# Around the third 7-product set: relu outputs and down weights ahead of its high parts, router terms and the last LoRA lot ahead of its low parts

**Profiler page.** The page is one execution under the profiler, slowest core; times in us unless marked ns, Lnnn a source line. Parts: engine busy times, 40 slices in busy tenths (PEclk is TensorE's granted clock), DMA queues, the critical chain, the costliest instruction groups (busy, mean ns, idle before and its releaser), DMA issues.

```text
span 265.6 us, 3631 instructions
## 1 busy us (share of the span) xinstructions
PE 260.6 (98%) x1153; PEld 212.2 (80%) x1153; DVE 174.5 (66%) x287; ACT 175.2 (66%) x280; POOL 165.7 (62%) x199
## 2 busy tenths in 40 slices
PE   8999999999999999999999999999999999999995
PEld 3778888887788878888888888888888888888884
DVE  0883777375997946667595767557866566665665
ACT  2757464547726379888986887677677776775650
POOL 2177998958857978798529999466366366331100
PEclk9999999999999999999999999999999999999999
DMA  5996120201032022202201122203112106000004
GB/s 189 370 335 228 42 79 0 84 1 39 0 118 84 8 71 80 81 1 79 83 0 50 32 79 79 80 0 81 42 40 79 64 18 199 0 0 0 2 1 158
DMA packets 11139, 19.76 MB, mean 74 GB/s; under 512 B 2000, under 2 KB 2256, under 8 KB 10992
## 3 DMA queue, kind: packets, MB, share of 16 engines
q1 hardware_dynamic: 10544, 18.61, 21.7%
q10 hardware_dynamic: 576, 0.92, 1.0%
HBM read 17.43 MB, written 2.10 MB: 74 GB/s over the span
## 4 chain that ended last, share of the span: by engine, by line
PE 94%; POOL 3%; issue 1%; DVE 1%; POOLq 0%; DVEq 0%
PE out_ps L761 16%; PE out_ps L762 16%; PE out_ps L765 16%; PE hid_ps L761 14%; PE hid_ps L762 14%; PE hid_ps L765 14%; PE hid_ps L962 2%; POOL up_lo L413 1%; PE hid_ps L801 1%; PE out_ps L891 1%; PE hid_ps L805 1%; PE hid_ps L809 1%; PE hid_ps L903 1%; POOL lora_st L244 1%; PE hid_ps L913 1%
## 5 line engine op out<-in xcount | busy, mean ns | idle before, releaser
L413 POOL TENSOR_TENSOR up_lo<-up_raw,up_hi 128x512 fp32r<-128x512 f32 x42 | 54.8, 1323 | 33.9 <-ACT up_hi L578 33.7
L765 PE MATMUL out_ps<-hid_hi,down_lo 128*128 128x512 f32 x190 | 74.1, 390 | 0.5 <-POOL down_lo L419 0.5
L761 PE MATMUL out_ps<-hid_hi,down_hi 128*128 128x512 f32 x190 | 74.1, 390 | 0.0
L762 PE MATMUL out_ps<-hid_lo,down_hi 128*128 128x512 f32 x190 | 74.0, 389 | 0.0
L761 PE MATMUL hid_ps<-act_hi,up_hi 128*128 128x512 f32 x165 | 64.6, 391 | 0.0
L762 PE MATMUL hid_ps<-act_lo,up_hi 128*128 128x512 f32 x165 | 64.3, 390 | 0.0
L765 PE MATMUL hid_ps<-act_hi,up_lo 128*128 128x512 f32 x165 | 64.2, 389 | 0.0
L610 ACT ACTIVATE hid_ps<-hid_ps,bias_sb 128x512 f32<-128x512 f32 x64 | 42.2, 659 | 28.8 <-DVE hid_ps L1083 17.7
L1057 DVE SCALAR_TENSOR_TENSOR hid_lo<-hid_ps,mix,hid_hi 128x512 fp32r<-128x512 f32 x64 | 47.8, 747 | 20.2 <-ACT hid_hi L624 19.7
L419 POOL TENSOR_TENSOR down_lo<-down_raw,down_hi 128x512 fp32r<-128x512 f32 x24 | 31.9, 1330 | 35.7 <-ACT down_hi L588 35.6
L624 ACT ACTIVATE hid_hi<-hid_ps,mix 128x512 fp32r<-128x512 f32 x64 | 44.1, 690 | 5.0 <-ACT hid_ps L610 0.4
(11 more groups left out here) (98 smaller groups left out, 244.7 us busy)
## 6 DMA issues: line engine op xcount, KB each, us to landing
up_raw<-in_w SPq DMA_DIRECT2D x16, 256.0 KB, 2.8
down_raw<-in_w SPq DMA_DIRECT2D x16, 256.0 KB, 2.6
lora_raw<-in_lora SPq DMA_DIRECT2D x10, 256.0 KB, 5.5
down_raw<-in_woT SPq DMA_DIRECT2D x8, 256.0 KB, 3.7
up_raw<-in_wiT SPq DMA_DIRECT2D x7, 256.0 KB, 4.9
outT<-x_sb SPq DMA_DIRECT2D x6, 256.0 KB, 3.6
x_sb<-in_x1T SPq DMA_DIRECT2D x1, 1024.0 KB, 8.3
x_sb<-in_x0bT SPq DMA_DIRECT2D x1, 512.0 KB, 3.9
```

The source lines that it names most:

```text
L413: ins = eng.tensor_tensor(up_lo[:, n, cols], up_raw[:, n, cols], f32(up_hi[:, n, cols]), ALU.subtract)
L761: eng.matmul(out, w_h, a_h, start=start, stop=False, skip_group_check=onto)
L762: eng.matmul(out, w_h, a_l, start=False, stop=False, skip_group_check=onto)
L765: return eng.matmul(out, w_l, a_h, start=False, stop=stop, skip_group_check=onto)
```

**Starting point.**

| | before |
|---|---|
| median of 3 runs | 267.22 us |
| profiled execution, its own time | 267.42 us |
| its span | 265.6 us |
| granted TensorE clock, mean | 0.998 of full speed |
| TensorE (PE) matmul busy | 260.6 us, 98% |
| VectorE (DVE) busy | 174.5 us, 66% |
| ScalarE (ACT) busy | 175.2 us, 66% |
| GpSimd (POOL) busy | 165.7 us, 62% |
| chain that ended last | PE 94%, POOL 3%, issue 1%, DVE 1% |
| POOL L413 (`up_low`, 128x512 each) | x42, mean 1323 ns |
| POOL L419 (`down_low`, 128x512) | x24, mean 1330 ns |

**Computes.**

```python
# conditional layer, expert c = itok[b]; F = 1024, rank 16 + 16
h = relu(x @ wi.T + 2*(x @ common_wi_a.T) @ common_wi_b.T + 2*(x @ wi_a[c].T) @ wi_b[c].T)
y =      h @ wo.T + 2*(h @ common_wo_a.T) @ common_wo_b.T + 2*(h @ wo_a[c].T) @ wo_b[c].T
# mixture: the router looks at the mean over the tokens, and picks 2 of 8 experts
probs = softmax(mean(y, tokens) @ gate_w);  (p1, e1), (p2, e2) = top_2(probs)
out = x + sum over k of p_k / (p1 + p2) * (gelu(y @ w1[e_k] + b1[e_k]) @ w2[e_k] + b2[e_k])
```

**Modification.** On GpSimd, `up_low(6)` leaves the end of set 4 and comes behind the wait for `neg_max` in set 5; `lora_low(1, 4)` takes its place at the end of set 4, behind `down_low(4)`; `up_low(7)` goes from set 5 to set 6, between the token sums and `raw_low`. On ScalarE, `up_high(6)` leaves its place between `hid_high(4, 1)` and `hid_high(4, 2)` and comes at the end of set 4, after `down_high(4)` and the high part of the last lot. Every operation stays on its engine, and none is added or removed.

```diff
--- before.py
+++ after.py
@@ -501,23 +501,23 @@
                     up_low(5)
                     weight_sums(6)
                     down_low(4)
-                    up_low(6)
+                    after((s_down_lo, 5))
+                    lora_low(1, 4)
                 elif q == 5:
                     logit_terms(0)
                     term_low(0)
-                    after((s_term_lo, 1))
-                    lora_low(1, 4)
 
 
                     eng.wait_ge(s_nmax, 1)
+                    up_low(6)
                     token_sum(1, 0)
                     token_sum(1, 1)
-                    up_low(7)
                     down_low(5)
                 elif q == 6:
                     eng.wait_ge(s_pick, TOP_K)
                     token_sum(1, 2)
                     token_sum(1, 3)
+                    up_low(7)
                     raw_low(eng, 1, 2)
                     raw_low(eng, 1, 3)
                     down_low(6)
@@ -713,9 +713,9 @@
                         cond_out(GROUP_LAST.index(q - 1), 0)
                     if seven(q):
                         hid_high(q, 1)
-                        if q + 2 < N_COND:
-                            up_high(q + 2)
-                        if q == 6:
+                        if q == 5:
+                            up_high(7)
+                        elif q == 6:
                             sum_high(1, 1)
                         hid_high(q, 2)
                         down_high(q)
@@ -729,6 +729,8 @@
                     if q + 1 == N_COND:
                         up_high(q + 2)
                     others(q)
+                    if q == 4:
+                        up_high(6)
                 else:
                     down_high(q)
                     if q in LOGITS_AT:
```

**Forecast.** TensorE, 98% busy, was taken to bound the kernel. Closing two gaps worth 1.0 to 1.4 us, with about 0.8 us returning and set 6's weights at 83.7, left 0.3 to 0.4 us gain: 266.9 us, range 265.9 to 267.9.

**Outcome.** Change in run time: -0.33%.

| | before | after |
|---|---|---|
| median | 267.48 us (22 runs) | 266.44 us (22 runs) |
| lowest to highest | 266.74 to 268.29 | 265.84 to 267.26 |
| ratio to before | | 0.9967, 95% interval 0.9954 to 0.9979 |
| span of the profiled execution | 265.6 us | 265.1 us |

What follows compares the result with a forecast made beforehand.

Steps and rivals of the forecast that it cites:

- TensorE's two gaps: Idle TensorE time around sets 5 and 6, at 61.86 and 67.06; with slower first matmuls they cost 1.0 to 1.4 us.
- the second gap: 0.35 us idle at 67.06, where TensorE's factor product waits for the last LoRA lot; predicted to close.
- TensorE's idle time is all there is to win: TensorE is 98% busy, so only its idling around sets 5 and 6 can be gained, less any new idle time.
- the first gap: 0.51 us idle at 61.86, down product of set 4; blamed on the 1.06 us up_high(6) in ScalarE's in-order queue.
- moving the last LoRA lot: On GpSimd the lot follows down_lo(4), near 62, well before 66, so the factor product no longer waits.
- about 0.8 us comes back at the down product of set 5: GpSimd's work after neg_max (66.5) ends down_lo(5) at 72.9; TensorE wants it near 72.1: a new 0.8 us wait.
- The chain of 2.5 + 2.55 + 1.3 us: GpSimd after neg_max: up_low(6) with its two 512-column parts 2.5, token sums 2.55, down_low(5) 1.3 us, ending at 72.9.
- the second pick would move forward only 0.2 us: Held by set 6's r1 copy behind sum_high(1,0) on ScalarE, the pick comes at 75.85, only 0.2 us earlier.
- GpSimd's operations would stretch in the longer chain: Strongest way to slower: three GpSimd operations stretch half a microsecond each beside VectorE's, delaying the pick: 268.7 us; slower had chance 0.10.
- its last step: From the pick at 75.85, GpSimd's work puts down_lo(6) at 83.7 instead of 83.5; TensorE read it at 84.02.

**Why the prediction was right in its range, and its gain too small.**

**Main cause.** The kernel gained because ScalarE no longer converts the 128x1024 high parts of set 6's up weights (1.06 us) ahead of the relu output and the down weights of set 4. With that reorder alone, and GpSimd's order as before, the kernel took 265.71 us against 267.36, ratio 0.9937, and of TensorE's two gaps only a wait of 0.05 us with a slow restart was left. With GpSimd's reorder alone it took 267.55 us, ratio 1.0008: no gain. The whole change measured 0.9967. In TensorE's time, read from each matmul's start against the same matmul's in the kernel before, with the difference of the first 6 us taken off, ScalarE's reorder alone is worth 1.24 us; GpSimd's part adds the last 0.18 at the second gap and gives 0.50 back behind it, which leaves the 0.92 of the whole change.

**That TensorE's idle time is all there is to win: right.** Its two gaps (0.51 and 0.35 us of printed idle time) were the only ones near the change. Closed, they gave 0.81 and 0.61 us by the starts of the matmuls, 1.42 together, where the prediction had 1.0 to 1.4 and its sum used the 1.4. The printed idle time counts a gap too low, since the next start was already due 0.23 us after the last one and the restart is slow (0.50 us for a matmul against 0.39).

**That the first gap comes from ScalarE's queue: right.** The low down weights of set 4 ended at 60.59 in the changed kernel (60.3 expected, and 60.27 with the first 6 us of that execution set right: they ran 0.32 us late, ahead of anything the change touches), ahead of their use at 61.48. With GpSimd's reorder alone the gap stayed, at 0.52 us idle.

**That moving the last LoRA lot is what closes the second gap: it is not needed.** The prediction closed this gap by putting the lot right behind the down weights. With GpSimd's old order but ScalarE's new one, everything in GpSimd's queue moves up by itself, and the lot was done at 65.07, with TensorE taking it at 65.22: the gap shrank to 0.05 us. A second wait downstream of the first on the same queue can be the first one's echo, as it was here.

**That about 0.8 us comes back at the down product of set 5: the mis-sized term.** The wait exists and is where it was put, but it cost 0.32 us with its restart. The chain of 2.5 + 2.55 + 1.3 us on GpSimd was right to 0.1 us; its start was wrong. The prediction let `neg_max` free GpSimd at 66.5; it was 66.30, or 65.98 without the 0.32 us of late start. The reason is a cost that moved away with the lot. The scaling of the 8 logits on VectorE, just ahead of `neg_max`, and GpSimd beside it, in the kernel before:

```profile
66.34 0.60 DVE L1113 TENSOR_SCALAR logit<-logit 128x8 f32<-128x8 f32 x1
```

```profile
65.38 1.53 POOL L244 TENSOR_TENSOR lora_st<-lora_raw,lora_st 32x256 fp32r<-32x256 f32 x2
```

and in the changed kernel, where GpSimd idles at that time:

```profile
65.66 0.17 DVE L1115 TENSOR_SCALAR logit<-logit 128x8 f32<-128x8 f32 x1
```

Before, it ended at 66.94, and the lot's low parts on GpSimd at 66.91. After, it starts 1.0 us earlier with the late start taken off, which is what the prediction allowed for, and is also 0.43 us shorter, which the prediction left out. With one extra 0.74 us operation put on GpSimd there it took 0.58 us again, the wait at the down product of set 5 cost TensorE 0.70 us by the starts, close to the 0.8 forecast, and the kernel was slower than the whole change by 0.5 us (ratio 0.9986 against 0.9967).

**That the second pick would move forward only 0.2 us: it moved 0.8.** It freed GpSimd at 75.56, or 75.24 with the start taken off, against 76.05 before and 75.85 expected. The prediction held it back by the copy that stands behind the token sums on ScalarE; that copy ended at 72.93, and VectorE's first pick at 73.01, with one of its steps held until GpSimd's low down weights ended (72.64 and 72.60). VectorE went on at 73.02. Both hang on the chain that `neg_max` starts on GpSimd, and both came earlier with it; the trace doesn't tell which of the two bound. The low down weights of set 6 were ready at 83.26, and TensorE took them at 83.31, which cost 0.18 us with the slow restart and small drifts, where the sum had about 0.3.

**That GpSimd's operations would stretch in the longer chain, as the way to slower: it did not happen.** They took 2.56, 2.55 and 1.29 us, as before. It was VectorE's small operations that stretched: in the first pick, one of 0.23 us in the kernel before took 1.02.

**The size.** The forecast was 266.9 us from 267.22, a gain of 0.3 to 0.4 us; measured were 0.9 us. The range (265.9 to 267.9) and the forecast of a change within 0.5% held; the gain was sized under half of what it was. As a sum, 1.4 less 0.8 less about 0.3 was forecast, and 1.42 less 0.32 less 0.18 came: most of the difference is the 0.8 us that were to come back at set 5. But the forecast gain was set by its last step, the low down weights of set 6 ready at 83.7 where TensorE had read them at 84.02; with the term of set 5 right and this one as forecast, it would still have been 0.3 us. By the traces both terms were missed for one reason, a `neg_max` that came 0.5 us earlier than forecast.

**The better order.** With the low up weights of set 6 ahead of GpSimd's wait for `neg_max`, which is 2.80 us of idle time, the traces show nothing given back (1.39 and 1.42 us net in two runs, against 0.92 and 0.88 for the whole change). The medians, 266.55 and 266.32 us, don't tell it from the whole change (266.44 and 266.64), but the profiled executions' own times do, each less the start of its first factor product: 260.09 and 260.11 us against 260.60 and 260.59. By the medians ScalarE's reorder alone was the fastest of all (265.71 us), but counted in the same way it comes to 260.28.

**What to carry to other kernels.**

Where a bottleneck engine waits twice within one stage for the same helper queue, undo the first wait alone before reordering for the second. When work is moved behind a wait, look for idle time ahead of that wait: 2.5 us of work fitted into 2.8 us here, and put behind it they delayed all that followed. A small operation that a chain hangs on is priced by what the other engine does at that moment, so when its neighbour moves, price it again.

**What the runs showed of the hardware.**

**Some tiny VectorE operations last until GpSimd's operation in flight ends.** The same scaling of 128x8 values in SBUF in six kernels:

| kernel | scaling starts | lasts | ends | GpSimd's operations then end |
|---|---|---|---|---|
| before | 66.34 | 0.60 | 66.94 | 66.91 |
| whole change | 65.66 | 0.17 | 65.83 | idle |
| ScalarE's order alone | 64.80 | 0.31 | 65.11 | 65.07 |
| GpSimd's order alone | 65.50 | 0.17 | 65.67 | idle |
| low up weights ahead of neg_max | 65.17 | 0.38 | 65.55 | 65.53 |
| one more GpSimd operation | 65.63 | 0.58 | 66.21 | 66.19 |

In the changed kernel the router's next steps show which kinds of operation are held:

```profile
70.68 0.15 DVE L1121 RECIPROCAL small<-exp_sum 128x1 f32<-128x1 f32 x1
70.87 0.52 DVE L1122 TENSOR_SCALAR prob<-expo,small 128x8 f32<-128x8 f32 x1
71.42 0.16 DVE L1125 TENSOR_REDUCE small<-prob 128x1 f32<-128x8 f32 x1
71.62 1.02 DVE L1126 SCALAR_TENSOR_TENSOR key<-prob,small,rank 128x8 f32<-128x8 f32 x1
```

GpSimd was busy all that time, with token sums to 71.35 and low weights from 71.31 to 72.60. The reciprocal and the maximum were not held: they took 0.15 and 0.16 us. The scaling ended at 71.39, with the token sums, and the operation that reads two tensors in SBUF ended at 72.64, with the low weights; the same operation took 0.23 us at 74.88, with GpSimd idle.

The Trainium skill, "SBUF — State Buffer", section "SBUF: two separate sides", says that VectorE and GpSimd share one pair of ports under an exclusive lock, held for a whole instruction, and that VectorE needs it in a two-port mode, or with two inputs in SBUF against a GpSimd operation that reads SBUF. The ends in the table and the rows above, each within 0.04 us of the end of a GpSimd operation, agree with it. That the scalings, which have one input tensor, ran in a two-port mode is not shown by any run here.

**The first 6 us differ between executions.** The first factor product started between 5.26 and 6.28 us in the eight profiled executions. That is as large as the whole gain here, and is why small gains are read from the starts of matmuls behind it. With it taken off, the profiled executions' own times fall in line with the traces: 261.46 us before, 260.60 and 260.59 for the whole change, 260.28 with ScalarE's order alone, 261.44 with GpSimd's alone, 261.03 with one more GpSimd operation, 260.09 and 260.11 with the earlier low up weights.
